# Routing shares applied to the hidden values of the first expert stage, and the gather-and-add of its results done by DMA

## What was changed

- Routing, first mixture: for every group VectorE subtracts the largest chosen logit (`shift_group`), ScalarE takes `tanh(x/2)` of the rest (`tangents`), and VectorE turns that into `exp(x) = (1 + tanh) / (1 - tanh)`, normalises and halves it (`share_group`, seven small operations), and writes the shares into the token rows' last columns before they are scattered. The exponential and the shares at the end of this stage are gone there.
- Experts, first mixture: VectorE finds each sorted row's share with three small operations (`shares`), and the gate's one product becomes two, one for each tile of the pair, that multiply by the share too.
- Attention: each gather adds its row to `x_res` in the DMA (`compute_op=ALU.add`). `yk` and `combine` are gone. A gather of a tile waits for the one before it to have landed, and the gathers are spread over the GpSimd work of a stage.
- Attention: the copy of transposed pack 1 moves from ScalarE to VectorE.
- Every block leaves out GpSimd's drain at its end.

```diff
@@ -199,7 +201,7 @@
         fills = [(b - a) * XW // ZERO for a, b in zip(bounds, bounds[1:])]
-        block = m.stack.enter_context(nc.Block())
+        block = m.stack.enter_context(nc.Block(no_gpsimd_drain=True))
 
@@ -247,6 +249,8 @@
                     root(g // 2 + 1)
+                if first_layer:
+                    pool.wait_ge(shared_out, g + 1)
                 pool.wait_ge(rows_ready, g + 1)
@@ -377,6 +381,26 @@
 
+            def shift_group(g):
+
+                its = chosen[:, :, g * GT:(g + 1) * GT]
+                link(nc.vector.tensor_reduce(best[:, 0:GT], its.rearrange("p k t -> p t k"), AX.X, ALU.max))
+                nc.vector.tensor_tensor(its, its, best[:, 0:GT].unsqueeze(1).broadcast_to([P, K, GT]),
+                                        ALU.subtract).then_inc(routed, 1)
+
+            def share_group(g):
+
+                th, tot_g = ex[:, :, g * GT:(g + 1) * GT], tot[:, 0:GT]
+                v.wait_ge(ex_done, g + 1)
+                link(nc.vector.tensor_scalar(under, th, -1.0, 1.0, ALU.mult, ALU.add))
+                link(nc.vector.reciprocal(under, under))
+                link(nc.vector.scalar_tensor_tensor(th, th, 1.0, under, ALU.add, ALU.mult))
+                link(nc.vector.tensor_reduce(tot_g, th.rearrange("p k t -> p t k"), AX.X, ALU.add))
+                link(nc.vector.tensor_scalar(tot_g, tot_g, 2.0, None, ALU.mult))
+                link(nc.vector.reciprocal(tot_g, tot_g))
+                nc.vector.tensor_tensor(xn[:, g * GT:(g + 1) * GT, D + K:XW].rearrange("p t k -> p k t"), th,
+                                        tot_g.unsqueeze(1).broadcast_to([P, K, GT]), ALU.mult).then_inc(shared_out, 1)
+
             def owners():
@@ -424,12 +447,14 @@
                     take_logits(g)
+                    shift_group(g)
                     if g:
...
                     gate(g, 2)
+                    share_group(g)
                     take_rows(g)
@@ -462,10 +487,12 @@
                 take_logits(NG - 1)
-            shift_logits()
+            if late:
+                shift_logits()
             add_shared(groups - 1, 0)
             owners()
-            shares()
+            if late:
+                shares()
             add_shared(groups - 1, 1)
@@ -490,6 +517,12 @@
                 nc.scalar.activation(hT[g % 2][:, c, :], p_g[c % 2][:, :], ACT.Silu).then_inc(silu_done, 1)
+
+            def tangents(g):
+
+                act.wait_ge(routed, g + 1)
+                its = slice(g * GT, (g + 1) * GT)
+                nc.scalar.activation(ex[:, :, its], chosen[:, :, its], ACT.Tanh, scale=0.5).then_inc(ex_done, 1)
 
@@ -505,13 +538,16 @@
                 silu(g, 1)
+                if first_layer:
+                    tangents(g)
                 silu(g, 2)
...
                     keep_logits(g + 1)
-            exponentials()
+            if late:
+                exponentials()
 
@@ -747,6 +786,7 @@
                     pool.wait_ge(xT_done, s - 4 + 3)
+                    pool.wait_ge(share_link, 3 * (s - 4) + 2)
                 pool.dma_start(xt[s % 4][:, :, :], src[:, s, :, :]).then_inc(x_in[s % 4], 16)
@@ -896,8 +936,15 @@
 
-            def gate(p, b):
-                if real(p):
+            def gate(p, b, q):
+                if real(p) and not scatters:
+                    v.wait_ge(silu_done, p + 3)
+                    v.wait_ge(share_link, 3 * p + 3)
+                    for j in range(2):
+                        last = nc.vector.scalar_tensor_tensor(h[b][:, j, :], sg[b][:, j, :], share[q][:, j:j + 1],
+                                                              p_u[b][:, j * P + F:(j + 1) * P], ALU.mult, ALU.mult)
+                    last.then_inc(h_done, 1)
+                elif real(p):
                     v.wait_ge(silu_done, p + 3)
@@ -907,6 +954,19 @@
                     nc.vector.tensor_copy(hT[q][:, :], p_h[q % 2]).then_inc(hT_copied, 1)
+
+            def shares(s, q):
+
+                if real(s) and not scatters:
+                    b = q % 2
+                    v.wait_ge(x_in[q], (s - q) * 4 + 16)
+                    nc.vector.tensor_tensor(ours[b][:, :, :], xt[q][:, :, D:D + K],
+                                            st.tag[:, ds(2 * s, 2)].unsqueeze(2).broadcast_to([P, 2, K]),
+                                            ALU.is_equal).then_inc(share_link, 1)
+                    v.wait_ge(share_link, 3 * s + 1)
+                    nc.vector.tensor_tensor(ours[b][:, :, :], ours[b][:, :, :], xt[q][:, :, D + K:XW], ALU.mult).then_inc(share_link, 1)
+                    v.wait_ge(share_link, 3 * s + 2)
+                    nc.vector.tensor_reduce(share[q][:, :], ours[b][:, :, :], AX.X, ALU.add).then_inc(share_link, 1)
 
@@ -926,10 +986,12 @@
                 keep_hidden(s - 2, (q + 2) % 4)
-                gate(s - 1, 1)
+                gate(s - 1, 1, (q + 3) % 4)
+                shares(s, q)
                 destinations(s, q)
                 keep_hidden(s - 1, (q + 3) % 4)
-                gate(s, 0)
+                gate(s, 0, q)
+                shares(s + 1, q + 1)
                 destinations(s + 1, q + 1)
@@ -1293,34 +1353,35 @@
 
-            def take(b, par, ks):
+            def take(b, par, k):
 
                 if there(b):
-                    if ks[0] == 0:
-                        wait(pool, combined, TB * K * (b - 1))
-                    for k in ks:
-                        for j in range(TB):
-                            t = TB * b + j
-                            pool.indirect_dma_start(yk[TB * par + j][:, k, :], None, io.results[0:NX * P, :],
-                                                    bass.IndirectOffsetOnAxis(ap=st.rows[:, k, t:t + 1], axis=0))\
-                                .then_inc(got[TB * par + j], 16)
+                    for j in range(TB):
+                        t = TB * b + j
+                        wait(pool, got[TB * par + j], (b // 2 * K + k) * 16)
+                        pool.indirect_dma_start(X[:, t * D:(t + 1) * D], None, io.results[0:NX * P, :],
+                                                bass.IndirectOffsetOnAxis(ap=st.rows[:, k, t:t + 1], axis=0),
+                                                compute_op=ALU.add).then_inc(got[TB * par + j], 16)
 
             def stage(s, par):
-                take(s + 3, 1 - par, (0, 1, 2))
+                take(s + 3, 1 - par, 0)
                 add_turned(s + 1, 0)
                 first_rest(s + 1, 0)
+                take(s + 3, 1 - par, 1)
                 add_turned(s + 1, 1)
-                take(s + 3, 1 - par, (3,))
                 third_parts(s + 1, 0)
                 first_rest(s + 1, 1)
+                take(s + 3, 1 - par, 2)
                 third_parts(s + 1, 1)
...
                 place_v(s + 1, 1 - par)
+                take(s + 3, 1 - par, 3)
                 if par:
...
                 stage(s, s % 2)
+            pool.wait_ge(out_rstd_ready, B)
 
@@ -1370,22 +1431,11 @@
 
-            def combine(b, par, ks):
+            def summed(b, par):
 
                 if there(b):
-                    for k in ks:
-                        for j in range(TB):
-                            t, before = TB * b + j, TB * K * b + TB * k
-                            if k:
-                                v.wait_ge(combined, before - TB + j + 1)
-                            else:
-                                v.wait_ge(got[TB * par + j], (b - par) * 8 * K + 16 * K)
-                            nc.vector.scalar_tensor_tensor(X[:, ds(t * D, D)], yk[TB * par + j][:, k, :], st.comb_t(t, k),
-                                                           X[:, ds(t * D, D)], ALU.mult, ALU.add).then_inc(combined, 1)
-
-            def summed(b):
-                if there(b):
-                    v.wait_ge(combined, K * TB * (b + 1))
+                    for j in range(TB):
+                        v.wait_ge(got[TB * par + j], (b - par) * 8 * K + 16 * K)
 
@@ -1440,29 +1490,22 @@
                     if k == 9:
-                        summed(s + 2)
+                        summed(s + 2, par)
                     elif k == 12 and there(s - 2):
...
                     maximum(s, k)
-                    if k == 0:
-                        combine(s + 2, par, (0,))
-                    elif k == 1:
+                    if k == 1:
                         divide(s - 2, 0)
...
                         turn(s + 1, 0)
-                        combine(s + 2, par, (1,))
                     elif k == 4:
                         divide(s - 2, 1)
-                    elif k == 5:
-                        combine(s + 2, par, (2,))
                     elif k == 6:
...
                         split_max(s, 0)
-                    elif k == 8:
-                        combine(s + 2, par, (3,))
                     elif k == 9:
@@ -1470,6 +1513,7 @@
                     elif k == 12:
+                        keep_qkT(s + 1, 1 - par, 1)
                         out_stats(s - 2, par)
@@ -1569,8 +1613,6 @@
```

(14 more changed lines are left out.)

## The program it belongs to

```python
x = x + 0.5 * ffn(layernorm(x), ...)     # first mixture
x = x + attn(layernorm(x), wq, wk, wv, wo)   # 16 heads of 16, 8 key/value heads, causal mask by blocks of 128
x = x + 0.5 * ffn(layernorm(x), ...)     # second mixture, the same weights

def ffn(x, ...):                         # E = 64 experts of F = 64, K = 4 per token, D = 256
    logits = flat @ router_w
    scores = softmax(logits)
    _, topk_idx = top_k(logits + router_bias, K)
    topk_scores = take_along_axis(scores, topk_idx)
    topk_scores = topk_scores / topk_scores.sum(-1)
    comb = zeros((n, E)).at[tokens, topk_idx].set(topk_scores)
    g = silu(einsum('nd,edf->nef', flat, wg)); u = einsum('nd,edf->nef', flat, wu)
    routed = einsum('ne,nef,efd->nd', comb, g * u, wd)
    shared = (silu(flat @ swg) * (flat @ swu)) @ swd      # summed over 2 shared experts
    return routed + shared
```

## The kernel as it stood

| | before |
|---|---|
| median of 3 runs | 1493.31 us (1487.03 to 1495.82) |
| profiled execution, its time | 1493.66 us |
| profiled execution, its span | 1491.8 us |
| busy: PE, DVE, ACT, POOL | 1258.0, 906.6, 711.2, 857.2 us |
| granted TensorE clock, mean | 0.941 |
| first routing stage, last scatter issued | 246 us |
| attention, first gather issued | 487 us |
| attention's full pipeline | about 550 to 940 us |

### One profiled run, no edit

How to read it: one execution, slowest core, us unless ns; L and a number is a source line. 1 busy time by engine, 2 the same in 40 slices (tenths; PEclk the granted TensorE clock), 3 DMA queues, 4 the chain that set the end, 5 groups by cost and what they waited for, 6 DMA issues and landing times. The chain is left out here.

```text
span 1491.8 us, 27796 instructions
## 1 busy us (share of the span) xinstructions
PE 1258.0 (84%) x7970; PEld 814.2 (55%) x7971; DVE 906.6 (61%) x2890; ACT 711.2 (48%) x1370; POOL 857.2 (57%) x1056
## 2 busy tenths in 40 slices
PE   5999993999997168989999899679999399988866
PEld 3565652777775044545555454346565277666643
DVE  5778762222221479999999997268686343356536
ACT  1111111666564058988898898311111065555540
POOL 1575655444443776777777732046666467777760
PEclk9999996999999569999999999779999699999988
DMA  9993324899896311111111100122223378899974
GB/s 369 394 398 112 119 81 143 256 298 299 279 299 223 100 43 44 37 49 35 49 35 49 35 0 1 70 102 105 93 107 121 129 243 274 261 327 360 353 270 155
DMA packets 111701, 250.54 MB, mean 168 GB/s; under 512 B 23184, under 2 KB 56592, under 8 KB 110224
## 3 DMA queue, kind: packets, MB, share of 16 engines
q0 software_dynamic: 43008, 127.71, 24.9%
q1 hardware_dynamic: 61136, 106.47, 21.2%
q10 hardware_dynamic: 7488, 15.57, 3.1%
HBM read 134.58 MB, written 115.08 MB: 167 GB/s over the span
## 5 line engine op out<-in xcount | busy, mean ns | idle before, releaser
L253 POOL DMA_INDIRECT sorted_x<-r_xn,rows x256 | 258.0, 1008 | 190.5 <-DVE rows L353 103.6
L761 POOL DMA_INDIRECT results<-e_y,e_dest x192 | 186.9, 973 | 81.7 <-issue 43.9
L796 PE MATMUL e_p_u<-up,e_xT 128*128 x1536 | 210.4, 281 | 6.8 <-ACT e_hT L852 5.5
L796 PEld LDWEIGHTS e_p_u<-up,e_xT 128*128 128x128 f32 x1536 | 191.1, 196 | 12.9 <-issue 12.4
L1339 DVE TENSOR_REDUCE a_mx<-a_p_s 128x2 f32<-128x512 f32 x256 | 172.3, 682 | 14.7 <-PE a_p_s L1594 13.0
L788 PE MATMUL e_p_x<-ident,e_xt 128*128 128x128 f32 x768 | 128.6, 292 | 62.0 <-DMA e_xt<-sorted_x 60.8
L859 ACT ACTIVATE e_y<-e_p_y 128x512 f32<-128x512 f32 x192 | 114.6, 597 | 119.6 <-PE e_p_y L811 60.6
L492 ACT ACTIVATE r_hT<-r_p_g 128x512 f32<-128x512 f32 x60 | 35.8, 597 | 277.4 <-PE r_p_u L524 277.4
L1493 ACT ACTIVATE a_prob<-a_p_e 128x512 f32<-128x512 f32 x256 | 148.9, 606 | 10.2 <-PE a_p_e L1605 8.5
L788 PEld LDWEIGHTS e_p_x<-ident,e_xt 128*128 128x128 f32 x768 | 83.4, 144 | 126.4 <-DMA e_xt<-sorted_x 76.2
L841 ACT ACTIVATE e_xT<-e_p_x 128x512 f32<-128x512 f32 x192 | 114.4, 596 | 74.8 <-PE e_p_x L788 65.7
(11 more groups left out here) (209 smaller groups left out, 2280.5 us busy)
## 6 DMA issues: line engine op xcount, KB each, us to landing
sorted_x<-r_scratch SPq DMA_DIRECT2D x48, 528.0 KB, 16.4
e_xt<-sorted_x POOLq DMA_DIRECT2D x96, 264.0 KB, 4.3
e_xt<-sorted_x SPq DMA_DIRECT2D x96, 264.0 KB
e_dn<-in_dn SPq DMA_DIRECT2D x384, 64.0 KB, 3.3
results<-e_y POOLq DMA_DIRECT2D x96, 256.0 KB, 3.7
yk<-results ACTq DMA_DIRECT2D x24, 512.0 KB
up<-in_up SPq DMA_DIRECT2D x2, 4096.0 KB, 21.1
up<-in_up SPq DMA_DIRECT2D x8, 1024.0 KB, 5.3
```

The lines of the kernel that those rows point to most:

```text
L253: pool.indirect_dma_start(io.sorted_x[:, :], bass.IndirectOffsetOnAxis(ap=st.rows[:, k, t:t + 1], axis=0), xn[:, t, :], None).then_inc(sca ...
L761: pool.indirect_dma_start(io.results[:, :], bass.IndirectOffsetOnAxis(ap=dest[:, i:i + 1], axis=0), y[p % 4][:, j, :], None).then_inc(y_ou ...
L796: last = nc.tensor.matmul(p_u[b][:, j * P:(j + 1) * P], xT[b][:, j, c, :], st.up[:, ds(at[j] + c * 2 * F, 2 * F)], start=(c == 0), stop=(c ...
```

## Measured

The edit cost 0.87% of the run time.

The kernel became slower: 1506.17 us median (1501.71 to 1507.78) against 1492.82 us (1487.03 to 1495.82) of before on the same chips, a ratio of 1.0087 (95% interval 1.0059 to 1.0116), 13 us. The profiled execution after has a span of 1499.8 us, the quickest of its runs, against 1491.8 us.

The account below looks back on a forecast made before the run. It took VectorE to set attention's pace, with TensorE's 23.6 us a stage as soft floor. Stages -32, fill +13, first routing +8, drains -5 sum to -16 us: 1477 us, range 1445 to 1515.

Parts of the forecast that it names:

- GpSimd keeps the 8 gathers of a stage: Attention stages: GpSimd still issues 8 gathers, each waiting for the one before to land; no extra issue time was charged.
- The waits for landing would be mostly hidden: Attention stages: each gather's wait for the previous one to land would mostly hide between GpSimd's other work.
- The way to the other side: Attention: landing of about 6 us stretches stages to about 27 us, fill by 25 us; about 1530 us; slower chance 0.22.
- Freeing VectorE would shorten the stages to about 24 us: Attention: VectorE falls from 24.5 to about 20.5 us a stage; stages 2.0 us shorter, 32 us over 16.
- The fill, 13 us: Attention's pipeline filling: seven dependent rounds of two gathers, about 4.5 us each, delay the first root 11 us; 13 us altogether.
- The first routing stage, 6 us by TensorE and 2 us by the last scatters: First routing: small VectorE operations and a tangent between silus cost TensorE 6 us; last scatters come 2 us later.
- The first expert stage costs nothing: First expert stage: TensorE and DMA set the pace, so the added products cost nothing.
- The drains, "perhaps 5 us": Block ends: leaving out GpSimd's drains gives back perhaps 5 us.

## Afterwards

### Why the prediction was wrong

The prediction was 1477 us, a gain of 16 us; the kernel lost 13 us. The change had the DMA add the gathered rows to the residual, took VectorE's products away and spread the gathers over a stage. The main cause of the loss is GpSimd's own time for a gather that adds: it occupies GpSimd 1572 ns, a plain one some 980 to 1000 ns, and in a row they start 1.86 us apart against 1.26. Eight of them in each attention stage put 4.8 us more into GpSimd's list. Some 3.6 us of that took the place of waits for VectorE and ScalarE (44.3 us in a stretch of 260 us before, 6.6 us after); the rest, and the fill of attention's pipeline, made the kernel longer. Taking the adding out of the gathers alone, with every wait and place kept (and the gathered rows left out of the sum), took the changed kernel from 1506.2 to 1481.7 us. An idle GpSimd operation of 0.74 us behind each of those plain gathers took it to 1520.4 us, with no adding at all. With half of the gathers adding it took 1491.8 and 1493.6 us, depending on which half.

- *"GpSimd keeps the 8 gathers of a stage", at their old price.* This is the step that failed. The prediction charged only the wait for landing to the adding gather, and foresaw stages of 24 us, 2 us shorter, 32 us in all. A pair of stages became 54.0 us instead of 50.9, and attention's part of the change cost 29 us where 19 us of gain were foreseen (32 less the 13 of the fill). The Trainium skill, in "DMA: Bandwidth & Descriptors", section "SWDGE vs HWDGE vs iDMA", says of DMAs issued from GpSimd that one of its cores "runs C++ to compute the descriptor bytes". The traces agree that such a DMA costs the engine time, 999 ns for a plain gather before and 1572 ns for one that adds.
- *The waits for landing would be mostly hidden.* That held in the steady stages. A gather that adds landed 3.8 us after its issue, a plain one 2.8 us, and GpSimd waited for none there. With separate targets and no such waits the pair of stages was the same 54.0 us.
- *The way to the other side.* It was put as a landing time of about 6 us that stretches the stages to 27 us, 1530 us in all. The stages did become 27.0 us. The engine was the right one and the cause was not: no landing wait, but issue time. As the fill was 9.8 us longer and not 25, and the drains gave back more, the time was 1506 us.
- *Freeing VectorE would shorten the stages to about 24 us.* This too was sized too high, and from a wrong length: the 260 us were taken for ten stages of 26.0 us, but a pair took 50.9 us, so they held 10.2 stages of 25.45 us, and 24 us would have been a gain of 1.45 us each, 23 us in all. With plain gathers and nobody adding them at all, the quickest pair took 49.3 us against 50.4 us with the products in place (and the drains and shares as in the changed kernel), some 0.6 us a stage; and that kernel was no faster (1481.7 against 1477.0 us). TensorE's granted clock was 0.97 from 640 to 900 us there, against 1.00, and VectorE's small operations on the maxima took 580 and 709 ns on average instead of 175 and 356. Between 560 and 930 us, 32 of its 33 stretched operations end within 0.33 us of the end of an elementwise operation of GpSimd. So a freed VectorE still ran into GpSimd; what holds the stages at 24.6 us was not isolated by a run.
- *The fill, 13 us.* The size was near, the mechanism only in part right. Seven rounds of two gathers do stand before the first root, which came 28.3 us behind the first gather instead of 20.3, and the fill grew by 9.8 us. The first round took 5.6 us and the others 3.7 to 4.1; no row stood behind the 4.5 us put for one. But the waits for landing are only 3.1 us of this: with gathers that add and do not wait the root came at 25.2 us. With the same waits and plain gathers it came at 20.9 us and the fill was 47.8 us, about as before. So most of it is again GpSimd's time.
- *The first routing stage, 6 us by TensorE and 2 us by the last scatters.* About right in size: its last scatter came 6.8 us later, 1 us of which also stands between the kernel before and the same kernel without its drains, and the last four groups took 26.5 to 26.8 us each, against 25.8 to 26.5. How much of it is TensorE's and how much the scatters' was not told apart. The tangent between the silus took 0.22 us and no table load stood beside it, while the exponential of before had one of 1.28 us. The Trainium skill, in "ScalarE: Activation LUTs", section "Table sets: the hidden batching unit", says that functions are loaded in named sets and that a load is only needed for a switch of sets; the trace agrees for this pair.
- *The first expert stage costs nothing.* Right: 223.8 against 223.2 us, though VectorE was busy 111.5 us there instead of 46.9.
- *The drains, "perhaps 5 us".* Mis-sized by a factor of three. Left out alone in the kernel before, they gave 17.3 us (1476.5 against 1493.8 us): 7.1 us at the boundary from experts to attention, about as much at the last one, and 1 to 2 us at each of the others.

The sum as it came out: attention's part of the change +29 us (1506.2 against 1477.0 us with it undone), drains -17 us, the shares in routing and experts near 0, together +12 us, against 13 us measured.

### What to carry to other kernels

Price an indirect DMA that adds by the time it takes from GpSimd, not only by its bytes or its landing: here 1.86 us for 128 rows of 1 KB against 1.26 us for a plain one. When work moves off the busiest engine, add up the list of the engine that takes it on, each gap behind an instruction included; GpSimd looked free with 178.9 of 260 us busy, but with 18.5 us of gaps behind its gathers and eight times 0.6 us a stage its list comes to 246 us. And bundle nothing unmeasured: the drains alone were a gain of 17 us that the rest of the change ate up. Where two engines wait for each other in turn, look for the work that stands on that path, since taking work off beside it gives nothing.

### What the runs showed of the hardware

- A gather of 128 rows that adds occupies GpSimd 1572 ns and lands 3.8 us after its issue; a plain one 975 to 999 ns and 2.8 us. Where an operation of GpSimd follows the gather at once, it starts 1.0 us after the gather's start in both cases, and its record is 0.6 us longer behind one that adds (a root 1.31 us instead of 0.73). The DMA share in attention rose from 0.12 to 0.27 with adding, and the packets of GpSimd's queue from 43008 to 55296, for the same 127.71 MB.
- The drain of GpSimd at the end of a block cost between 1 and 7 us, most behind the expert stages (7.1 us behind the first, though the stores had landed).
- Moving a 1.0 us operation off GpSimd brought next to nothing (a pair of stages 53.5 us instead of 54.0) where the next operation waits for the engine that took it over: 18.2 us of waits appeared for the 19 operations that went.
- VectorE's operations on 128x16 elements, 175 and 356 ns in the changed kernel, took 580 and 709 ns with plain gathers in the same places. Single ones took up to 1.9 us and ended within 0.05 us of the end of an elementwise operation of GpSimd that ran beside them. The trace shows the coincidence; no run isolated the reason.
